# Loading x over all 128 partitions from one queue instead of in 32-partition pieces from two

## The chip, the cores and the metric

The kernel runs on one core of a Trainium2 chip. The metric is the time on the device, in microseconds (us), as the median of several runs. It computes in fp32 with TensorE, by splitting every fp32 operand into a high part and a low part.

## What is computed

The reference, cut to what matters (B = 2048, 32 features of 64 numbers, HID1 = 1024, HID2 = 512, HOF = 64):

```python
gram = jnp.einsum('bnd,bmd->bnm', x, x)
pairs = gram[:, _IU, _JU]                 # the 496 pairs i < j
flat = x.reshape(x.shape[0], -1)          # 2048 numbers a row
h = _batchnorm(jax.nn.relu(flat @ W1 + b1), g1, beta1)
h = _batchnorm(jax.nn.relu(h @ W2 + b2), g2, beta2)
hof = h @ W3 + b3
inter = jnp.concatenate([hof, pairs], axis=1)
return inter @ Wc + bc
```

The batch norms take mean and variance over the whole batch. x is 16 MB, W1 8 MB, W2 2 MB.

## The kernel before

The batch is cut into four tiles of 512 rows (TILES = 4, NT = 512). The contraction over the 2048 numbers of a row runs in 16 k-steps of 128 (KT = 16). W1 is taken in two halves of 512 columns, so all of x is needed twice: the visits v = 1 to 4 of x use W1's first half and, beside it, the pair term (`c_hl`, lines 461 and 462), and the visits V_B = 5 to 8 use the second half. The first tile is worked in two halves of 256 rows, v = 0 and 1, at the start; v = 2, 3, 4 are batch tiles 1, 2, 3; v = 5 (V_B) is batch tile 0 again; v = 6, 7, 8 are tiles 1, 2, 3 again. This text calls "T2" to "T8" the time at which the first turn of visit v = 2 to 8 starts.

A tile of x lies raw in `x_raw`, 128 partitions x 16 groups x 512 numbers, 4.19 MB, and there is only one such buffer. Partition 32 q + j holds quarter q (512 of the 2048 numbers) of rows j*16 + g for the groups g = 0 to 15. VectorE turns it with 16 transposes in blocks of 32x32 (`turn`, line 578), one for each k-step, into `xT` or into a free part of `h1`. For every k-step ScalarE then casts the high part (`hi_of_x`, line 321), VectorE subtracts for the low part (`lo_of_x`, line 589), and TensorE makes three matmuls for each of four column blocks (lines 435 to 437), two more for the pair term. x_hl has four slots, so ScalarE and VectorE run at most four k-steps ahead of TensorE. For the pair term POOL adds the parts up again (line 290) and VectorE multiplies and sums (lines 600 and 607).

W1's pieces (256 KB, one for each k-step, line 224) are cast by ScalarE (line 315) and get their low part on POOL (line 284). In the first half each has its own place; in the second half four staging slots are used in turn, and SP waits for the cast and the low part of piece k-4 before it issues piece k.

Order of work around the change: every engine's list is written by hand. VectorE issues the turns of a visit two at a time within its first eight k-steps (k = 2k+1 and 2k+2), and the turn 0 of the next visit at the last k-step (k = 15) of this one; in the first visit's second half the three first turns of v = 2 come at k = 13 to 15, and the turns of v = 1 come three at a time from k = 12 of v = 0 on. Turn 0 waits for the whole tile of x, and everything behind it on VectorE waits with it, the low parts of the next k-steps among it. A reload of x waits until all 16 turns of the tile before are made (`turned`).

Queues: SP issues W1's first piece, quarters 0 and 1 of x's first half (groups 0 to 7), W1's pieces 1 to 11, quarters 0 and 1 of the other half, W1's pieces 12 to 15, six parameter vectors, 31 rows of Wc (line 244), and then quarters 0 and 1 of every later tile; W1's second half goes between the tile of v = 5 and that of v = 6. ScalarE issues quarters 2 and 3, at fixed places within its own list. A quarter of a tile is one DMA of 1 MB (half a tile: 512 KB): 32 partitions, 2 KB runs. The semaphore waits count 16 for every DMA.

Of the kernel before, what the change touches and what calls it, by code (L numbers as in the profile page):

```python
# [35 lines left out]
P = 128  # L36
# [4 lines left out]
NT = 512  # L41
TILES = B // NT
# [7 lines left out]
HL_SLOTS = 4  # L50
W_STAGE = 4
PROD = 2
BLKS = NT // 32
HB = NT // 2
HALVES = (slice(0, BLKS // 2), slice(BLKS // 2, BLKS))
V_B = TILES + 1
# [3 lines left out]
HALF1_AT = 3 * KT // 4  # L60
C_AT = KT - 6
TURN_HALF = 3
TURNED_EARLY = KT // 2


def build(nc, x, W1, b1, g1, beta1, W2, b2, g2, beta2, W3, b3, Wc, bc, out):
    ctx = ExitStack()
    with ctx:
        def sb(name, shape, dt=FP32):
            return ctx.enter_context(nc.sbuf_tensor(name, shape, dt))  # L70

        def sem(name):
            return ctx.enter_context(nc.semaphore(name))
# [5 lines left out]
        x_raw = sb("x_raw", [P, BLKS, NT])  # L79
# [56 lines left out]
        x_first = sem("x_first")  # L136
        x_loaded = sem("x_loaded")
# [43 lines left out]
        y_ready = sem("y_ready")  # L181
        dve_chain = sem("dve_chain")

        x_v = x.rearrange("(n j g) i d -> n j g (i d)", n=TILES, j=32)
        w1_v = W1.rearrange("(i t e) n -> t i e n", t=KT, e=DK)
        VE = [K2 // 2, K2 // 2] + [1] * M2
        AT_W2 = list(range(TURNED_EARLY + 1, KT, 2))
# [7 lines left out]
        def w_stage(s, k):  # L195

            return h1[:, k // TILES, k % TILES, :] if s == 0 else h1[:, K2 - 2, k % W_STAGE, :]

        def load_x(eng, n, quarters, done, groups=slice(0, BLKS)):

            for q in quarters:
                eng.dma_start(x_raw[32 * q:32 * q + 32, groups, :],
                              x_v[n, :, groups, q * NT:(q + 1) * NT]).then_inc(done, 16)

        def reload_x(eng, v, n, quarters, done=x_loaded, groups=slice(0, BLKS)):
            eng.wait_ge(turned, v * KT)
            load_x(eng, n, quarters, done, groups)

        def row(tiles):
            return tiles.rearrange("p n c -> p (n c)")  # L210
# [6 lines left out]
        @block.sync  # L217
        def _(sp):
            def load_w1(s, k):
                if s:  # L220

                    sp.wait_ge(w_hi, KT + max(k - W_STAGE + 1, 0))
                    sp.wait_ge(w_lo, KT + max(k - W_STAGE + 1, 0))
                sp.dma_start(w_stage(s, k), w1_v[k, :, :, s * HALF:(s + 1) * HALF]).then_inc(w_loaded[k], 16)

            load_w1(0, 0)
            load_x(sp, 0, (0, 1), x_first, HALVES[0])
            for k in range(1, HALF1_AT):
                load_w1(0, k)
            load_x(sp, 0, (0, 1), x_loaded, HALVES[1])  # L230
            for k in range(HALF1_AT, KT):
                load_w1(0, k)
            for i, v in enumerate((b1, g1, beta1)):
                sp.dma_start(par_rows[i * K2:(i + 1) * K2, :],
                             v.rearrange("(m p) -> m p", p=P)).then_inc(par_loaded, 16)
            for i, v in enumerate((b2, g2, beta2)):
                sp.dma_start(par_rows[3 * K2 + i * M2:3 * K2 + (i + 1) * M2, :],
                             v.rearrange("(m p) -> m p", p=P)).then_inc(par_loaded, 16)

            sp.wait_ge(pool_set, 1)  # L240
            for i in range(NF - 1):
                at = HO + i * (2 * NF - i - 1) // 2
                src = Wc[at:at + NF - 1 - i, :].rearrange("a o -> o a").to_broadcast([DK, NF - 1 - i])
                sp.dma_start(c_raw[DK * i:DK * i + DK, i + 1:NF], src).then_inc(c_loaded, 16)
            reload_x(sp, 1, 1, (0, 1), x_first, HALVES[0])
            reload_x(sp, 2, 1, (0, 1), x_loaded, HALVES[1])
            with sp.Fori(2, TILES) as n:
                reload_x(sp, n + 1, n, (0, 1))
            reload_x(sp, V_B, 0, (0, 1))
            sp.wait_ge(c_split, 2)  # L250
            for k in range(KT):
                load_w1(1, k)
            with sp.Fori(1, TILES) as n:
                reload_x(sp, n + V_B, n, (0, 1))

            sp.wait_ge(turned, V_END * KT)
            sp.dma_start(w2_raw, W2.rearrange("(k p) n -> p k n", p=P)).then_inc(w2_loaded, 16)

            sp.wait_ge(x_lo, V_END * KT)
            sp.dma_start(w3, W3.rearrange("(m p) h -> p m h", p=P)).then_inc(l3_loaded, 16)  # L260
            sp.dma_start(wc_b, Wc[0:HO, :].rearrange("a o -> o a").to_broadcast([P, HO])).then_inc(l3_loaded, 16)
            sp.dma_start(b3_b, b3.rearrange("(o a) -> o a", o=1).to_broadcast([P, HO])).then_inc(l3_loaded, 16)
            sp.dma_start(bc_b[:, :], bc.rearrange("(o a) -> o a", o=1).to_broadcast([P, 1])).then_inc(l3_loaded, 16)
            sp.wait_ge(y_ready, TILES)
            sp.dma_start(out.rearrange("(o c) e -> o (c e)", o=1),
                         y_sb.rearrange("o n c -> o (n c)")).then_inc(y_stored, 16)
            sp.wait_ge(y_stored, 16)
# [35 lines left out]

        @block.scalar
        def _(act):
            load_x(act, 0, (2, 3), x_first, HALVES[0])

            act.wait_ge(pool_set, 2)
            act.copy(warm[:, :], ones[:, 0:1])

# [6 lines left out]
            def hi_of_x(v, k, many, cols=slice(0, NT), first=False):  # L317
                act.wait_ge(turned, v * KT + k + 1)
                if not (first and k < HL_SLOTS):
                    act.wait_ge(pe_steps, v * KT + k - HL_SLOTS + 1)  # L320
                act.copy(x_hl[:, k % HL_SLOTS, 0, cols], turned_slot(many, k)[:, cols]).then_inc(x_hi, 1)  # L321
# [40 lines left out]
            def tile1(s, v, n, n_next):  # L362
                many = s == 0
                for k in range(KT):
                    if k == HL_SLOTS - 1:
                        relu1(s, v, n - 1)
                    hi_of_x(v, k, many)
                    if k == TURNED_EARLY + 1 and n_next is not None:
                        reload_x(act, v + 1, n_next, (2, 3))
                    if n_next is None and k == TURNED_EARLY:  # L370
                        root(0)
                    if n_next is None and k in AT_W2:
                        hi_of_w2(AT_W2.index(k))


            for k in range(KT):
                hi_of_w1(0, k)
                if k == TURNED_EARLY - 2:
                    load_x(act, 0, (2, 3), x_loaded, HALVES[1])
                hi_of_x(0, k, True, slice(0, HB), first=True)  # L380
                if k == HALF1_AT + 1:
                    reload_x(act, 1, 1, (2, 3), x_first, HALVES[0])
            for k in range(KT):
                hi_of_x(1, k, True, slice(HB, NT))
                if k == HL_SLOTS + 1:
                    reload_x(act, 2, 1, (2, 3), x_loaded, HALVES[1])
                if k == KT - 2:
                    act.wait_ge(c_built, 2)
                    act.copy(c_hl[:, 0, :], c_full[:, :, :].rearrange("p j e -> p (j e)")).then_inc(c_split, 1)
# [6 lines left out]
            for k in range(KT):  # L396
                if k == HL_SLOTS - 1:
                    relu1(0, V_B, TILES - 1)
                hi_of_w1(1, k)
                hi_of_x(V_B, k, True)  # L400
                if k == TURNED_EARLY + 1:
                    reload_x(act, V_B + 1, 1, (2, 3))
            act.wait_ge(w_lo, 2 * KT)
            with act.Fori(1, TILES - 1) as n:
                tile1(1, n + V_B, n, n + 1)
# [128 lines left out]
        def _(dve):  # L534
# [26 lines left out]
            def turn(v, k, many, half=None, reused=True, pairs_prev=None, new_halves=False):  # L561

                if k == 0:
                    if half == 0:
                        dve.wait_ge(x_first, 64)
                    else:
                        dve.wait_ge(x_loaded, v * 64)
                        if new_halves:
                            dve.wait_ge(x_first, 128)
                if not many and k >= XT_SLOTS:  # L570
                    dve.wait_ge(x_lo, v * KT + k - XT_SLOTS + 1)
                elif reused:
                    dve.wait_ge(x_lo, (v - 1) * KT + (k if many or pairs_prev is not None else k + XT_SLOTS) + 1)
                    if pairs_prev is not None:
                        dve.wait_ge(prod_done, pairs_prev * KT + k + 1)
                g = slice(0, BLKS) if half is None else slice(half * BLKS // 2, (half + 1) * BLKS // 2)
                cols = slice(g.start * 32, g.stop * 32)
                dve.transpose(turned_slot(many, k)[:, cols],  # L578
                              x_raw[:, g, :].rearrange("p b (i d) -> p b i d", d=D)[:, :, :, DK * k:DK * k + DK]
                              ).then_inc(turned, 1)  # L580
# [233 lines left out]
```

## Time and profile before

| | |
|---|---|
| time, median of 3 runs | 500.09 us (499.73 to 501.54) |
| span of the profiled execution | 501.8 us |
| mean granted TensorE clock | 0.996 |
| TensorE busy | 488.4 us, 97% |
| VectorE busy | 339.2 us, 68% |
| ScalarE busy | 160.2 us, 32% |
| POOL busy | 128.6 us, 26% |
| DMA | 44.60 MB, mean 89 GB/s, 23980 packets |

PE is TensorE's matmuls, PEld its weight loads, DVE VectorE, ACT ScalarE, SP the engine that only issues DMAs and waits; "SPq" and "ACTq" are the instructions that the sequencers of SP and ScalarE handle, DMA issues above all. Slices divide the span in 40, each digit being tenths of busy time. Times are from the start of the span unless said otherwise.

### The profile page before, as it was taken

To read this page: it belongs to the slowest core of one execution; us is meant where nothing else is said; L and a number is where in the kernel's file an instruction comes from. 1 tells how busy PE (TensorE), PEld (TensorE's weight loads), DVE (VectorE), ACT (ScalarE), POOL (GpSimd) and SP (SyncE) were. 2 spreads that over 40 slices of the span, in tenths; PEclk is the share of its full clock that TensorE was granted. 3 is DMA by queue.
4 is the path that set the end of the run, shared out by engine and by line. 5 is a ranking of instruction groups with operands and counts; after the bars stand their busy time and mean duration, and the time that the engine had idled before them with its cause. 6 is when DMAs were issued, how large, how long until landed. Compare 5 with 4: busy or idle time off the path is not lost. (4 is left out here: it accounts for less than half of the span.)

```text
span 501.8 us, 7225 instructions
## 1 busy us (share of the span) xinstructions
PE 488.4 (97%) x2312; PEld 406.4 (81%) x2312; DVE 339.2 (68%) x588; ACT 160.2 (32%) x276; POOL 128.6 (26%) x104
## 2 busy tenths in 40 slices
PE   4989999999999999999999999999999999999997
PEld 4989988888888888888887888888888888888882
DVE  0886598579957996689957934742785574542586
ACT  1642341114111311253323222422433373342412
POOL 1780063334444434477990000000000000000000
PEclk9998999999999999999999999999999999999999
DMA  8999303920193009622891084059013000000000
GB/s 195 310 230 201 75 1 67 220 49 1 41 233 63 0 20 247 154 82 72 181 228 23 2 231 105 0 122 212 0 24 143 16 0 1 1 0 0 1 1 1
DMA packets 23980, 44.60 MB, mean 89 GB/s; under 512 B 2413, under 2 KB 2449, under 8 KB 23953
## 3 DMA queue, kind: packets, MB, share of 16 engines
q1 hardware_dynamic: 15442, 27.50, 23.3%
q10 hardware_dynamic: 8512, 16.78, 15.1%
q8 instruction: 13, 0.21, 0.2%
q14 instruction: 13, 0.11, 0.1%
HBM read 44.26 MB, written 0.01 MB: 88 GB/s over the span
## 5 line engine op out<-in xcount | busy, mean ns | idle before, releaser
L435 PE MATMUL ps<-x_hl,w_hl 128*128 128x512 f32 (+1 forms) x576 | 212.5, 369 | 2.5 <-issue 2.3
L437 PE MATMUL ps<-x_hl,w_hl 128*128 128x512 f32 (+1 forms) x576 | 212.1, 368 | 0.0
L436 PE MATMUL ps<-x_hl,w_hl 128*128 128x512 f32 (+1 forms) x576 | 211.1, 367 | 0.0
L435 PEld LDWEIGHTS ps<-x_hl,w_hl 128*128 128x128 f32 x576 | 109.3, 190 | 21.1 <-issue 2.1
L437 PEld LDWEIGHTS ps<-x_hl,w_hl 128*128 128x128 f32 x576 | 109.2, 190 | 18.2
L436 PEld LDWEIGHTS ps<-x_hl,w_hl 128*128 128x128 f32 x576 | 109.3, 190 | 18.1
L321 ACT CAST x_hl<-xT 128x512 fp32r<-128x512 f32 (+1 forms) x96 | 56.0, 585 | 164.4 <-PE ps L437 81.0
L589 DVE TENSOR_TENSOR x_hl<-xT,x_hl 128x512 fp32r<-128x512 f32 (+1 forms) x96 | 66.2, 691 | 51.6 <-ACT x_hl L321 49.4
L578 DVE STREAM_TRANSPOSE xT<-x_raw 128x512 f32<-128x512 f32 (+1 forms) x96 | 58.9, 646 | 22.5 <-DMA x_raw<-in_r_x_dram 22.2
L589 DVE TENSOR_TENSOR x_hl<-h,x_hl 128x512 fp32r<-128x512 f32 (+1 forms) x48 | 37.5, 788 | 35.2 <-ACT x_hl L321 35.1
L290 POOL TENSOR_TENSOR xT<-xT,x_hl 128x512 f32<-128x512 f32 x32 | 41.4, 1294 | 72.5 <-DVE x_hl L589 71.3
L290 POOL TENSOR_TENSOR h<-h,x_hl 128x512 f32<-128x512 f32 x32 | 41.3, 1292 | 45.1 <-DVE x_hl L589 45.1
L321 ACT CAST x_hl<-h 128x512 fp32r<-128x512 f32 (+1 forms) x48 | 26.3, 548 | 81.2 <-PE ps L462 71.7
L435 PE MATMUL ps<-w_hl 128*128 128x512 f32 x128 | 49.9, 390 | 0.0
L284 POOL TENSOR_TENSOR w_hl<-h,w_hl 128x512 fp32r<-128x512 f32 x32 | 45.8, 1445 | 16.0 <-ACT w_hl L315 14.1
L437 PE MATMUL ps<-w_hl 128*128 128x512 f32 x128 | 49.8, 389 | 0.0
L436 PE MATMUL ps<-w_hl 128*128 128x512 f32 x128 | 49.8, 389 | 0.0
L607 DVE TENSOR_TENSOR ps<-ps,pair_prod 128x512 f32<-128x512 f32 x56 | 38.0, 679 | 0.0
L702 DVE TENSOR_TENSOR w_hl<-h,w_hl 128x512 fp32r<-128x512 f32 x32 | 21.2, 688 | 24.8 <-ACT w_hl L352 24.6
L352 ACT CAST w_hl<-h 128x512 fp32r (+1 forms) x32 | 19.1, 618 | 36.7 <-PE ps L437 36.6
L436 PEld LDWEIGHTS ps<-w_hl 128*128 128x128 f32 x128 | 24.0, 188 | 5.0
L435 PEld LDWEIGHTS ps<-w_hl 128*128 128x128 f32 x128 | 24.0, 188 | 5.0
(82 smaller groups left out, 333.2 us busy)
## 6 DMA issues: line engine op xcount, KB each, us to landing
x_raw<-in_r_x_dram SPq DMA_DIRECT2D x12, 1024.0 KB, 11.9
x_raw<-in_r_x_dram ACTq DMA_DIRECT2D x12, 1024.0 KB, 14.8
h<-in_L_rec_W_dram SPq DMA_DIRECT2D x32, 256.0 KB, 11.7
x_raw<-in_r_x_dram ACTq DMA_DIRECT2D x8, 512.0 KB, 11.6
x_raw<-in_r_x_dram SPq DMA_DIRECT2D x8, 512.0 KB, 9.7
x_raw<-in_L_rec_W_dram SPq DMA_DIRECT2D x1, 2048.0 KB, 9.4
xT<-in_L_rec_W_dram SPq DMA_DIRECT2D x1, 128.0 KB, 2.1
xT<-in_L_rec_Wc_dram SPq DMA_DIRECT2D x1, 32.0 KB, 2.9
```

What stands on the lines that cost most here:

```text
L284: pool.tensor_tensor(w_hl[:, k, 1, :], w_stage(s, k), w_hl[:, k, 0, :].bitcast(FP32), ALU.subtract).then_inc(w_lo, 1)
L290: pool.tensor_tensor(turned_slot(True, k), turned_slot(True, k), x_hl[:, k % HL_SLOTS, 1, :].bitcast(FP32), ALU.add).then_inc(x_plus, 1)
L321: act.copy(x_hl[:, k % HL_SLOTS, 0, cols], turned_slot(many, k)[:, cols]).then_inc(x_hi, 1)
L352: act.copy(w_hl[:, K2 + k, 0, :], h1[:, k, n, :]).then_inc(h_hi, 1)
L435: pe.matmul(acc, w_hi_ap, x_hi_ap, start=start, stop=False)
L436: pe.matmul(acc, w_hi_ap, x_lo_ap, start=False, stop=False)
L437: return pe.matmul(acc, w_lo_ap, x_hi_ap, start=False, stop=stop)
L578: dve.transpose(turned_slot(many, k)[:, cols], x_raw[:, g, :].rearrange("p b (i d) -> p b i d", d=D)[:, :, :, DK * k:DK * k + DK]).then_in ...
L589: dve.tensor_tensor(x_hl[:, k % HL_SLOTS, 1, cols], turned_slot(many, k)[:, cols], x_hl[:, k % HL_SLOTS, 0, cols].bitcast(FP32), ALU.subtr ...
L607: dve.tensor_tensor(ps_sum if k < KT - 1 else sum_in[:, n, :], ps_sum, pair_prod[:, k % PROD, :], ALU.add).then_inc(sum_done, 1)
L702: dve.tensor_tensor(w_hl[:, K2 + k, 1, :], h1[:, k, n, :], w_hl[:, K2 + k, 0, :].bitcast(FP32), ALU.subtract).then_inc(h_lo, 1)
```

## The change

x is loaded in pieces of one group g: 32 batch rows, all 128 partitions, 256 KB, so a tile is 16 DMAs instead of 4, and all are issued from SP, at the places where SP issued its two quarters. ScalarE's issues go. A piece is one row of a source view that has the quarter outermost, then j, then 512 numbers; its destination is `x_raw[:, g, :]`. The waits count the new number of DMAs.

```diff
-        x_v = x.rearrange("(n j g) i d -> n j g (i d)", n=TILES, j=32)
+        x_v = x.rearrange("(n j g) (q i) d -> n g q j (i d)", n=TILES, j=32, q=P // 32)
...
-        def load_x(eng, n, quarters, done, groups=slice(0, BLKS)):
-
-            for q in quarters:
-                eng.dma_start(x_raw[32 * q:32 * q + 32, groups, :],
-                              x_v[n, :, groups, q * NT:(q + 1) * NT]).then_inc(done, 16)
-
-        def reload_x(eng, v, n, quarters, done=x_loaded, groups=slice(0, BLKS)):
+        def load_x(eng, n, done, groups=slice(0, BLKS)):
+
+            for g in range(groups.start, groups.stop):
+                eng.dma_start(x_raw[:, g, :], x_v[n, g]).then_inc(done, 16)
+
+        def reload_x(eng, v, n, done=x_loaded, groups=slice(0, BLKS)):
             eng.wait_ge(turned, v * KT)
-            load_x(eng, n, quarters, done, groups)
+            load_x(eng, n, done, groups)
...
             load_w1(0, 0)
-            load_x(sp, 0, (0, 1), x_first, HALVES[0])
+            load_x(sp, 0, x_first, HALVES[0])
             for k in range(1, HALF1_AT):
                 load_w1(0, k)
-            load_x(sp, 0, (0, 1), x_loaded, HALVES[1])
+            load_x(sp, 0, x_loaded, HALVES[1])
             for k in range(HALF1_AT, KT):
                 load_w1(0, k)
...
-            reload_x(sp, 1, 1, (0, 1), x_first, HALVES[0])
-            reload_x(sp, 2, 1, (0, 1), x_loaded, HALVES[1])
+            reload_x(sp, 1, 1, x_first, HALVES[0])
+            reload_x(sp, 2, 1, x_loaded, HALVES[1])
             with sp.Fori(2, TILES) as n:
-                reload_x(sp, n + 1, n, (0, 1))
-            reload_x(sp, V_B, 0, (0, 1))
+                reload_x(sp, n + 1, n)
+            reload_x(sp, V_B, 0)
             sp.wait_ge(c_split, 2)
             for k in range(KT):
                 load_w1(1, k)
             with sp.Fori(1, TILES) as n:
-                reload_x(sp, n + V_B, n, (0, 1))
+                reload_x(sp, n + V_B, n)
...
         @block.scalar
         def _(act):
-            load_x(act, 0, (2, 3), x_first, HALVES[0])
-
...
-                    if k == TURNED_EARLY + 1 and n_next is not None:
-                        reload_x(act, v + 1, n_next, (2, 3))
...
-                        dve.wait_ge(x_first, 64)
+                        dve.wait_ge(x_first, 16 * (BLKS // 2))
+                    elif half == 1:
+                        dve.wait_ge(x_loaded, 16 * (BLKS // 2))
                     else:
-                        dve.wait_ge(x_loaded, v * 64)
+                        dve.wait_ge(x_loaded, (v - 1) * 16 * BLKS)
                         if new_halves:
-                            dve.wait_ge(x_first, 128)
+                            dve.wait_ge(x_first, 16 * BLKS)
```

Four more issues of quarters 2 and 3 on ScalarE's queue go in the same way.

## Rows read from the trace of the kernel before

**Rows 1.** The page: busy time of TensorE, and two rows of the 40 slices.

```profile
PE 488.4 (97%) x2312; PEld 406.4 (81%) x2312; DVE 339.2 (68%) x588; ACT 160.2 (32%) x276; POOL 128.6 (26%) x104
...
PEclk9998999999999999999999999999999999999999
DMA  8999303920193009622891084059013000000000
```

**Rows 2.** Waits of the whole run: engine, line, releaser: us, times, longest.

```profile
DVE xT L578 <- DMA x_raw<-in_r_x_dram: 22.2, 4, 13.9
```

**Rows 3.** Timelines of DVE and PE at the start, and a window's sums with its clock.

```profile
13.88 0.45 DVE L578 STREAM_TRANSPOSE xT<-x_raw 128x256 f32<-128x256 f32 x1 [13.88 <-DMA x_raw<-in_r_x_dram]
...
15.32 0.36 PE L435 MATMUL ps<-x_hl,w_hl 128*128 128x256 f32 x1 [0.44 <-issue]
...
34.98 1.10 DVE L578 STREAM_TRANSPOSE xT<-x_raw 128x256 f32<-128x256 f32 x3 [2.16 <-DMA x_raw<-in_r_x_dram]
...
36.49 0.36 PE L435 MATMUL ps<-x_hl,w_hl 128*128 128x256 f32 x1 [1.90 <-issue]
...
37.40:40.80 3.40, 3.40 (x19) 3.40 (x19) 3.40 (x9) 0.41 (x1) 0.75 (x1) 0.58 1.03 204
```

**Rows 4.** Turns (L578) of visits 2, 3, 4 and 6: durations, first and last start.

```profile
L578 DVE STREAM_TRANSPOSE xT<-x_raw x8: 662/698/705, 58.2 to 68.8; 128x512 f32<-128x512 f32 x8
L578 DVE STREAM_TRANSPOSE h<-x_raw x8: 665/686/703, 69.4 to 81.4; 128x512 f32<-128x512 f32 x8
...
L578 DVE STREAM_TRANSPOSE xT<-x_raw x8: 670/702/705, 106.8 to 120.2; 128x512 f32<-128x512 f32 x8
L578 DVE STREAM_TRANSPOSE h<-x_raw x8: 670/691/710, 120.8 to 133.4; 128x512 f32<-128x512 f32 x8
...
L578 DVE STREAM_TRANSPOSE xT<-x_raw x8: 669/702/704, 158.1 to 171.5; 128x512 f32<-128x512 f32 x8
...
L578 DVE STREAM_TRANSPOSE xT<-x_raw x16: 670/700/712, 266.4 to 288.4; 128x512 f32<-128x512 f32 x16
```

**Rows 5.** The page: DMA packets by size.

```profile
DMA packets 23980, 44.60 MB, mean 89 GB/s; under 512 B 2413, under 2 KB 2449, under 8 KB 23953
```

**Rows 6.** Windows of W1 pieces, both x queues, SP's x alone; last number: GB/s.

```profile
14.00:20.00 6.00, 5.44 (x44) 5.10 (x44) 5.38 (x12) 5.27 (x12) 4.58 (x4) 1.00 1.05 386
26.00:32.00 6.00, 6.00 (x52) 6.00 (x52) 6.00 (x6) 2.51 (x6) 6.00 (x5) 1.00 1.06 268
86.00:90.00 4.00, 4.00 (x19) 3.27 (x18) 2.39 (x4) 0.82 (x2) 1.29 (x1) 1.00 1.06 207
```

**Rows 7.** Line 224 from 211 to 240 us, W1's second half: issue to landing.

```profile
DMA to landing us min/median/max: 3.0/3.0/3.1
```

**Rows 8.** SP's timeline: start, us, line; and line 202's issues on ScalarE's queue.

```profile
1.50 1.20 SPq L202 DMA_DIRECT2D x_raw<-in_r_x_dram  x2
...
11.09 2.50 SPq L202 DMA_DIRECT2D x_raw<-in_r_x_dram  x1
...
17.30 0.54 SPq L234 DMA_DIRECT2D h<-in_L_rec_b_dram  x1
...
19.56 11.20 SPq L244 DMA_DIRECT2D c_raw<-in_L_rec_Wc_dram  x31
...
L202 ACTq DMA_DIRECT2D x_raw<-in_r_x_dram x20: 317/582/717, 0.7 to 334.2; - x20
```

**Rows 9.** Groups by line: count, busy us, mean ns of one (the POOL row: from 211 to 260 us).

```profile
L589 DVE TENSOR_TENSOR x_hl<-xT,x_hl 128x512 fp32r<-128x512 f32 (+1 forms) x96 | 66.2, 691 | 51.6 <-ACT x_hl L321 49.4 <-DVE mv L671 0.4 <-issue 0.2
L607 DVE TENSOR_TENSOR ps<-ps,pair_prod 128x512 f32<-128x512 f32 x56 | 38.0, 679 | 0.0
...
L284 POOL TENSOR_TENSOR w_hl<-h,w_hl 128x512 fp32r<-128x512 f32 x16 | 23.4, 1463 | 1.8 <-issue 1.7
```

**Rows 10.** The chain (start, us), and ScalarE's timeline near visit 8's second step.

```profile
298.65 0.23 PE ps L436
...
363.12 0.62 ACT L321 CAST x_hl<-xT 128x512 fp32r<-128x512 f32 x1 [1.58 <-PE ps L437]
```

More of the change, by code:

```diff
@@ L377, in _ @@
                 hi_of_w1(0, k)
-                if k == TURNED_EARLY - 2:
-                    load_x(act, 0, (2, 3), x_loaded, HALVES[1])
                 hi_of_x(0, k, True, slice(0, HB), first=True)
-                if k == HALF1_AT + 1:
-                    reload_x(act, 1, 1, (2, 3), x_first, HALVES[0])
             for k in range(KT):
                 hi_of_x(1, k, True, slice(HB, NT))
-                if k == HL_SLOTS + 1:
-                    reload_x(act, 2, 1, (2, 3), x_loaded, HALVES[1])
                 if k == KT - 2:
@@ L400, in _ @@
                 hi_of_x(V_B, k, True)
-                if k == TURNED_EARLY + 1:
-                    reload_x(act, V_B + 1, 1, (2, 3))
             act.wait_ge(w_lo, 2 * KT)
```

## The prediction

> **What bounds the kernel now.** I read the page's busy shares and slices first. TensorE is busy 488.4 of 501.8 us, DMA comes in bursts with zeros between them, and the granted clock is full almost everywhere [rows 1]. So a faster load can give back only the few gaps of TensorE, and a slower one costs nothing until it outlasts the time that it has. The waits show how near that is: VectorE, which turns x, waited 22.2 us for x in four places [rows 2]. The first is the start: the first turn waits until 13.88 and the first real matmul starts at 15.32. The second is the other half of batch tile 0, landed at 34.98, with a gap of 1.90 us on TensorE and then 3.4 us at a mean clock of 0.58 (partly at 1.2 GHz instead of 2.4) [rows 3]. After that every tile's first turn comes early enough that TensorE still has three or four k-steps in hand. x_raw holds one tile only, so a reload can start when the sixteen turns of the tile before are done: turns run from 106.8 to 134.1 (133.4 plus 0.7), the next tile's begin at 158.1, and only these 24 us are there for 4.19 MB [rows 4]. That is the slack to watch.
>
> **How many DMA engines take a piece.** The diff changes one thing that its words hide: the source pattern of a piece was 32 rows outermost (j), and is now 4 quarters outermost (q, then j, then 2 KB). What an outermost count does can be counted on the page. Under 512 B there are 2413 packets [rows 5]. Data of that size: W3 512 packets (128 partitions, four runs of 256 B), Wc, b3 and bc 128 each, the masked Wc rows 31x4 = 124, together 1020. The other 1393 are completion writes. If every one of the 115 DMAs ran on 16 engines there would be 1840. With 16 for the 77 whose outermost count is a multiple of 16 (32 W1, 40 x, W2 and the four last ones), 8 and 4 for the three 8-row and three 4-row parameter loads, 4 for the 31 Wc rows and 1 for the output, it is 1232 + 24 + 12 + 124 + 1 = 1393, exactly. So a DMA here runs on as many engines as divide its outermost count. In those small ones both sides count 4; no row has a source of 4 beside a destination of 128. Bounds: 4 engines if the smaller side decides, 16 if the destination does. I take 4, since the packets can only be cut where both sides can be cut, and the W1 loads (source 32 outermost, destination 128) show that the source's own dimension is kept.
>
> The Trainium skill says this outright, in "DMA: Bandwidth & Descriptors", section "Why a DMA increments its semaphore by 16 and not by 1": the number of engines is the largest one up to 16 that divides the slowest dimension of both patterns. By it the sum is the one below; the count above agrees for every DMA of this kernel.
>
> **The price of a tile on four engines.** W1 pieces (128 partitions, 16 engines) move at 386 GB/s, x pieces of 32 partitions from one queue at 207, from both queues at 268 [rows 6]. Packets are 2 KB in all three, so what differs is where they are written. 386/16 is 24.1 GB/s for one engine, four give 96.5: 43.5 us for 4.19 MB. That is the lower bound. The upper one: if the two engines of quarters 0 and 1 (and those of 2 and 3) get in each other's way all the time as the sixteen do on 32 partitions, it is 207/16 x 4 = 51.8 GB/s, 81.1 us. Between them I estimate: with both queues at work an engine writes to one half of the partitions or the other, two sharers meet half of the time, and the rate is lower by 386/268 = 1.44. So a meeting costs about 0.88 of a packet. Two engines that walk through 32 partitions four by four share a place one time in eight if their phases are free: 1 + 0.88/8 = 1.11, so 48.3 us for a tile and 24.15 for a half. I take that.
>
> The skill's "SBUF — State Buffer", section "Door 1: The DMA port swizzle", has the places: sixteen ports, and 32 partitions reach eight of them; partitions 0 to 31 and 32 to 63 share theirs. The 207 against 386 agrees. Read alone it speaks for the change, with 386 GB/s for every piece: that is the first rival.
>
> **What is removed, added, moved.** Removed: 20 issues on ScalarE's queue (0.58 us each [rows 8]), beside TensorE, worth nothing. Added: 128 issues on SP for 20; 16 for a tile at 0.58 are 9.3 us, hidden behind 48 us of data. Moved: quarters 2 and 3 of every tile go from ScalarE's queue to SP's, behind W1 pieces, 37 small loads, and the wait for W1's staging. The new waits of VectorE count the same bytes.
>
> **The sum**, in us from the start. From issue to landing a lone W1 piece takes 3.0 [rows 7], of which 262 KB/386 GB/s = 0.68 is data, so 2.3 is fixed.
> - First half of x: issued at 1.5 [rows 8], 1.5 + 2.3 + 24.15 = 28.0, where 13.9 was.
> - On the four engines W1 pieces 1 to 11 follow (7.5), x's other half (24.15), W1 12 to 15 (2.7): 62.3. TensorE stalls at k = 12 of the first half meanwhile.
> - T2, the turn of tile 1 as a whole: SP has the 31 Wc rows (11.2) and six parameters (2.3, 17.30 to 19.56) to issue first [rows 8]. If its queue never held it back this costs 0, if it is held to the last W1 piece 15.8 with the fixed 2.3. SP was held already (an issue of 2.50 us) but ran ahead: I take 3. T2 = 62.3 + 3 + 48.3 = 113.6 (58.2 before).
> - T3: turning takes 24.0 (58.2 to 82.1), then 2.3 + 48.3: 188.2. T4 and T5: 27.3 of turning [rows 4], 77.9 each; that phase is VectorE's own work (low part 0.69, sum 0.68, the product like it, two turns 1.3, together 3.3 a step [rows 4, 9]) and stays. 344.0.
> - T6: SP may issue the next x only behind W1's sixteenth second-half piece, which needs the POOL part of the twelfth done (four staging slots). TensorE starts 2.9 behind T5, seven steps of 3.3 must pass, then ScalarE's two casts (0.62 each) and POOL's 1.46 [rows 9, 10]: 29.5 with the issue. TensorE has idled for 45 us and I give it the clock loss of rows 3 (1.4; bounds 0 and 3.4). 344.0 + 29.5 + 1.4 + 50.6 = 425.5.
> - T7: 22.7 of turning [rows 4] + 50.6: 498.8. T8: no products now, so VectorE waits for TensorE alone: 2.1 + 4 steps of 12 x 0.23 [rows 10] + lo and two turns 2.0 = 15.2, + 1.4 + 50.6: 566.0.
> - The end: TensorE starts its last tile 2.1 behind T8 (turn, cast, lo). Before, that start was at 360.4 (363.12 less one step) [rows 10], and 141.4 remain to 501.8. With 1.4 for the clock: 710.9. W2's 2.1 MB (5.4 + 2.3 = 7.7 us at the W1 rate) hide behind the tile: they are issued at T8 + 15 and ScalarE asks for them at T8 + 19, with four steps of TensorE in hand.
>
> The profiled execution spans 501.8 us where the median is 500.09; 710.9 x 0.9966 is 709. A tile's load enters eight times (two halves, T2, and T3 to T8), so each microsecond in it is 8 in the end: with 43.5 it is 670, with 81.1 it is 970, and the SP term adds up to 13.
>
> **Rivals.**
> - Sixteen engines take each piece (the destination's 128 decides). Then a half tile takes 5.4 us, x is there at 9.2 instead of 13.9 (-4.7), the gap of 1.90 and its clock loss of 1.4 go, and nothing else can be gained, since TensorE is busy: 501.8 - 8.0 = 493.8, as a median 492. This is the case on the faster side; it decides from the point where a tile loads in under 24 us. For it: the W1 rate of rows 6 is just what 128-partition pieces do. Against it: the count of rows 5.
> - Sixteen engines, but SP's 16 issues for a tile (9.3 us) and its place behind Wc rows eat the gain: 500. The W1 pieces behind them landed with time in hand, so I hold this for unlikely.
> - Four engines in pairs that stay in step, since all four get their work from one instruction and walk through their partitions in the same order: 81.1 us a tile, 970. For it: equal starts. Against: with both queues the rate was 268, not 207, so phases do mix.
>
> **How the numbers follow.** Four engines, mostly out of each other's way (655 to 830): 0.73. Four engines in step (up to 985): 0.12. Sixteen and faster: 0.11. Sixteen and no change: 0.04. The likeliest case's own range is 655 to 830; to hold 8 in 10 it must take in most of the second, so 655 to 985. A measurement of this kernel tells 0.5% from no change. Faster 0.11, same 0.04, slower 0.85.
>
> **What would show it.** The number of packets: 128 x DMAs with 4 completion writes each instead of 40 with 16 make 2285 under 512 B; with 16 writes each it would be 3821. In the slices DMA at 2 or 3 tenths with some 87 GB/s for nearly the whole first 560 us, and no burst over 110 except W1's and W2's. From issue to landing far over 10 us. TensorE at about 488 us busy or a little more, near 69% of the span, with seven gaps of 20 to 40 us that VectorE's turn ends, released by the DMA of x. Turning phases of 24 and 27 us unchanged; where they differ, T3 to T6 were wrong. A first matmul at 29. I am wrong if the small packets come to 3821, or if TensorE's gaps stay under 2 us.

## The result, and the profile after

The changed kernel takes 683.88 us (683.2 to 685.66) where the kernel before takes 500.4 in the same comparison: a ratio of 1.365, with a 95% interval of 1.362 to 1.369. The forecast was 709 with 655 to 985 as the range. Each ratio in this text is estimated from all undisturbed runs of both kernels, so it need not be the quotient of the two medians.

The page after, from its parts 1, 2 and 6, against [rows 1] and [rows 5]:

```profile
span 683.9 us, 7431 instructions
...
PE 508.9 (74%) x2312; PEld 421.7 (62%) x2312; DVE 338.3 (49%) x588; ACT 159.8 (23%) x276; POOL 129.6 (19%) x104
...
PEclk9596976998699959995999559995998599999999
DMA  2732220022002200224222210221022030000000
GB/s 96 203 124 84 101 102 33 18 102 101 26 6 102 102 38 0 97 102 124 77 85 100 102 52 2 98 103 44 17 102 102 24 123 12 0 1 0 0 1 0
DMA packets 23852, 44.60 MB, mean 65 GB/s; under 512 B 2285, under 2 KB 2321, under 8 KB 23825
```

The same 44.60 MB move, but where x moves alone, the slices stand at 102 GB/s and the 16 DMA engines at two tenths of their time, a good quarter in the windows below. Packets under 512 B are 2285, exactly the number that four completion writes for each of 128 x DMAs make (2413 - 640 + 512). Who pays is in the waits, first rows of the whole run, against [rows 2]:

```profile
DVE xT L567 <- DMA x_raw<-in_r_x_dram: 195.7, 8, 33.4
ACT x_hl L318 <- DVE xT L567: 169.3, 13, 36.6
```

VectorE waited 195.7 us for x instead of 22.2. TensorE's busy time grew by 20.5 us as well, with the same 2312 matmuls: it is the clock, which falls in every long gap (the 5s and 6s in its row). So the span's 182.1 us more are 161.6 of TensorE idle and 20.5 of slower matmuls.

The turns of visits 3 to 8, against [rows 4] (line 567 is line 578 of before; in the changed kernel L578 is the low part, `lo_of_x`):

```profile
L567 DVE STREAM_TRANSPOSE xT<-x_raw x8: 670/700/712, 176.7 to 188.4; 128x512 f32<-128x512 f32 x8
L567 DVE STREAM_TRANSPOSE h<-x_raw x8: 668/690/704, 189.0 to 201.7; 128x512 f32<-128x512 f32 x8
...
L567 DVE STREAM_TRANSPOSE xT<-x_raw x8: 668/700/712, 246.4 to 258.4; 128x512 f32<-128x512 f32 x8
...
L567 DVE STREAM_TRANSPOSE xT<-x_raw x8: 664/696/712, 317.6 to 331.6; 128x512 f32<-128x512 f32 x8
L567 DVE STREAM_TRANSPOSE h<-x_raw x8: 664/683/702, 332.2 to 345.3; 128x512 f32<-128x512 f32 x8
...
L567 DVE STREAM_TRANSPOSE xT<-x_raw x16: 670/700/721, 402.9 to 424.8; 128x512 f32<-128x512 f32 x16
L567 DVE STREAM_TRANSPOSE xT<-x_raw x16: 670/704/711, 469.7 to 489.9; 128x512 f32<-128x512 f32 x16
L567 DVE STREAM_TRANSPOSE xT<-x_raw x16: 669/704/711, 534.7 to 554.7; 128x512 f32<-128x512 f32 x16
```

A last turn at 201.7 ends at 202.4, and the next tile's first is at 246.4: 44.0 us of load, where the kernel before has 24.0 from 134.1 to 158.1. Windows in which only x moves, the last three numbers being the clock, the share of the 16 DMA engines and GB/s, against [rows 6]:

```profile
140.00:160.00 20.00, 20.00 (x89) 16.36 (x88) 9.65 (x16) 3.12 (x5) 7.38 (x6) 1.00 0.27 102
215.00:230.00 15.00, 15.00 (x67) 12.29 (x66) 6.98 (x11) 1.87 (x3) 5.17 (x4) 1.00 0.27 103
```

A share of 0.27 where both kinds of 16-engine pieces show 1.05 or 1.06: four engines' worth of time, not sixteen.

### The profile page after: what moved, and what is told of

Same layout as the page of the kernel before. It is cut to its first block and busy times, and to the rows that moved or that the text cites. A ratio compares the mean times of both kernels' runs of the same rounds, so it can differ in the third digit from the quotient of the medians.

```text
span 683.9 us, 7431 instructions
## 1 busy us (share of the span) xinstructions
PE 508.9 (74%) x2312; PEld 421.7 (62%) x2312; DVE 338.3 (49%) x588; ACT 159.8 (23%) x276; POOL 129.6 (19%) x104
## 2 busy tenths in 40 slices
DMA packets 23852, 44.60 MB, mean 65 GB/s; under 512 B 2285, under 2 KB 2321, under 8 KB 23825
## 5 line engine op out<-in xcount | busy, mean ns | idle before, releaser
L422 PE MATMUL ps<-x_hl,w_hl 128*128 128x512 f32 (+1 forms) x576 | 221.0, 384 | 87.5 <-ACT h L329 38.1
L424 PE MATMUL ps<-x_hl,w_hl 128*128 128x512 f32 (+1 forms) x576 | 218.7, 380 | 0.0
L423 PE MATMUL ps<-x_hl,w_hl 128*128 128x512 f32 (+1 forms) x576 | 218.6, 379 | 0.0
L422 PEld LDWEIGHTS ps<-x_hl,w_hl 128*128 128x128 f32 x576 | 115.5, 201 | 107.9 <-ACT h L329 38.9
L567 DVE STREAM_TRANSPOSE xT<-x_raw 128x512 f32<-128x512 f32 (+1 forms) x96 | 58.9, 646 | 195.8 <-DMA x_raw<-in_r_x_dram 195.7
L423 PEld LDWEIGHTS ps<-x_hl,w_hl 128*128 128x128 f32 x576 | 115.5, 201 | 19.1
L424 PEld LDWEIGHTS ps<-x_hl,w_hl 128*128 128x128 f32 x576 | 115.1, 200 | 19.5
L578 DVE TENSOR_TENSOR x_hl<-xT,x_hl 128x512 fp32r<-128x512 f32 (+1 forms) x96 | 67.2, 701 | 48.3 <-ACT x_hl L318 47.0
L448 PE MATMUL ps<-x_hl,c_hl 128*128 128x512 f32 x64 | 26.8, 419 | 80.5 <-DVE pair_prod L589 80.5
L448 PEld LDWEIGHTS ps<-x_hl,c_hl 128*128 128x128 f32 x64 | 12.5, 195 | 84.7 <-DVE pair_prod L589 82.2
L578 DVE TENSOR_TENSOR x_hl<-h,x_hl 128x512 fp32r<-128x512 f32 (+1 forms) x48 | 36.5, 760 | 48.6 <-ACT x_hl L318 48.5
L312 ACT CAST w_hl<-h 128x512 fp32r<-128x512 f32 x32 | 19.7, 617 | 38.3 <-DMA h<-in_L_rec_W_dram 38.3
```

Of the source, the lines that this page charges most:

```text
L312: act.copy(w_hl[:, k, 0, :], w_stage(s, k)).then_inc(w_hi, 1)
L422: pe.matmul(acc, w_hi_ap, x_hi_ap, start=start, stop=False)
L423: pe.matmul(acc, w_hi_ap, x_lo_ap, start=False, stop=False)
L424: return pe.matmul(acc, w_lo_ap, x_hi_ap, start=False, stop=stop)
L448: pe.matmul(ps[4 + k % 2][:, :], c_hl[:, 0, :], hi, start=True, stop=False)
L567: dve.transpose(turned_slot(many, k)[:, cols], x_raw[:, g, :].rearrange("p b (i d) -> p b i d", d=D)[:, :, :, DK * k:DK * k + DK]).then_in ...
```

## The experiments

**Theory and rivals.** Theory "engines": a DMA runs on as many engines as divide its outermost count, 4 here, and 102 GB/s is what they give. Rivals: the single queue, the small pieces, and the place (128 partitions in one piece). Four runs separate them; a fifth puts the pieces on two queues.

**The queue alone** (q1_quarters_sp): the kernel before, with all four quarters issued by SP and none by ScalarE.

```diff
-            load_x(sp, 0, (0, 1), x_first, HALVES[0])
+            load_x(sp, 0, (0, 1, 2, 3), x_first, HALVES[0])
...
-            load_x(act, 0, (2, 3), x_first, HALVES[0])
```

The other places change in the same way.

> The move of the queue alone: the quarters of before (32 partitions, 1 MB, outermost count 32), all four issued by SP, none by ScalarE. Theory 'engines' (the source's outermost count of 4 confines a piece to 4 DMA engines, 102 GB/s): 16 engines work here, a tile moves at the 207 GB/s of one queue's 32-partition pieces, 20.3 us and 2.3 fixed, against the 24 us that a tile has, so 500 to 508 us. Rival 'queue' (everything in one queue, behind W1's pieces and 37 small loads, is what costs): most of the 183 us, 640 or more.

Measured: 511.9 us against 501.2, ratio 1.021 (1.018 to 1.024). The queue is not the 183 us, but it is more than I gave it. In the trace one gap on TensorE stands out. TensorE's, SP's and VectorE's timelines, and two windows:

```profile
275.19 0.79 PE L449 MATMUL ps<-x_hl,c_hl 128*128 128x512 f32 x1 [8.58 <-DVE pair_prod L588]
...
248.91 3.65 SPq L202 DMA_DIRECT2D x_raw<-in_r_x_dram  x4
...
272.31 0.71 DVE L566 STREAM_TRANSPOSE xT<-x_raw 128x512 f32<-128x512 f32 x1 [11.80 <-DMA x_raw<-in_r_x_dram]
...
82.00:92.00 10.00, 10.00 (x45) 8.20 (x44) 6.37 (x11) 1.86 (x3) 3.96 (x4) 1.00 0.98 203
268.00:278.00 10.00, 2.81 (x7) 2.23 (x8) 5.46 (x9) 1.99 (x4) 0.00 (x0) 0.55 0.26 51
```

It is the tile of visit 6, which SP issues at 248.91 only, behind W1's staged pieces, at the rate of one queue; in the kernel before, ScalarE had issued half of it at 239.85. VectorE's product, named as releaser, stands behind the turn at 272.31, which waited for x. Then the clock is low for some us too (0.55 from 268 to 278 us). My expectation left this place out.

**Small pieces** (q2_narrow256): the changed kernel, 16 DMAs of 256 KB a tile from SP as before, but of 32 partitions by 4 groups.

```diff
-            for g in range(groups.start, groups.stop):
-                eng.dma_start(x_raw[:, g, :], x_v[n, g]).then_inc(done, 16)
+            for g in range(groups.start, groups.stop, 4):
+                for q in range(4):
+                    eng.dma_start(x_raw[32 * q:32 * q + 32, g:g + 4, :],
+                                  x_v[n, :, g:g + 4, q * NT:(q + 1) * NT]).then_inc(done, 16)
```

> The changed kernel with the same 16 DMAs of 256 KB a tile, all from SP, but each of 32 partitions x 4 groups, outermost count 32. Theory 'engines': 16 completion writes for each x DMA again (3821 packets under 512 B), 207 GB/s, 500 to 508 us. Rival 'small pieces' (16 issues a tile and a completion between pieces cost): stays near 684 us.

Measured: 510.24 us, ratio 1.019 (1.016 to 1.021), with 3821 packets under 512 B. Same queue, same number of DMAs, same bytes in each as in the changed kernel, and 174 us less. That leaves only the shape. The small pieces cost nothing against the quarters of 1 MB (511.9), and they moved faster than I had expected, at 232 GB/s:

```profile
82.00:92.00 10.00, 10.00 (x46) 8.17 (x45) 6.19 (x11) 1.86 (x3) 4.25 (x4) 1.00 1.07 232
```

**Outermost count 128** (q3_outer128): the changed kernel with another source view.

```diff
-        x_v = x.rearrange("(n j g) (q i) d -> n g q j (i d)", n=TILES, j=32, q=P // 32)
+        x_v = x.rearrange("(n p r) (q i) d -> n r q p (i d)", n=TILES, r=4, q=4)
...
-                eng.dma_start(x_raw[:, g, :], x_v[n, g]).then_inc(done, 16)
+                eng.dma_start(x_raw[:, g, :], x_v[n, g // 4, g % 4]).then_inc(done, 16)
```

> The changed kernel with only the source view changed: 128 partitions, 256 KB, SP alone, but the source's outermost count is 128 (rows), not 4 (quarters). The rows land on other partitions, so the output is not the reference's; bytes, DMAs and all work behind them are the same. Theory 'engines': 16 engines, 3821 packets under 512 B, about 386 GB/s, a tile in 11 us, and the gap at the start goes: 492 to 495 us. Rival 'place' (writing all 128 partitions in one small piece is slow): near 684 us.

Measured: 496.49 us, ratio 0.992 (0.990 to 0.994). The clearest pair of the study: destination, size, number and queue are those of the changed kernel, and another source view, with 128 outermost instead of 4, makes 187 us. From its page, the first turn, a window of W1 and x, and one of x alone:

```profile
DMA packets 25388, 44.60 MB, mean 90 GB/s; under 512 B 3821, under 2 KB 3857, under 8 KB 25361
...
10.76 0.45 DVE L567 STREAM_TRANSPOSE xT<-x_raw 128x256 f32<-128x256 f32 x1 [10.76 <-DMA x_raw<-in_r_x_dram]
...
16.00:22.00 6.00, 6.00 (x53) 6.00 (x52) 6.00 (x13) 4.15 (x11) 6.00 (x5) 1.00 1.05 386
78.00:86.00 8.00, 8.00 (x37) 6.52 (x36) 4.19 (x8) 1.86 (x3) 3.15 (x3) 1.00 0.98 329
```

The start is 3.1 us earlier than in [rows 3] and the gap and the low clock at 35 us are gone. The view also changes the distance between a piece's rows. That does not make an engine faster: 329 GB/s are 20.6 for each of sixteen, where four engines at the old distance give 25.5 each. The gain is in their number.

**Outermost count 2** (q4_outer2): each piece in two of 64 partitions.

```diff
-                eng.dma_start(x_raw[:, g, :], x_v[n, g]).then_inc(done, 16)
+                for h in range(2):
+                    eng.dma_start(x_raw[64 * h:64 * h + 64, g, :],
+                                  x_v[n, g, 2 * h:2 * h + 2]).then_inc(done, 16)
```

> The changed kernel with each piece cut in two of 64 partitions, so that the source's outermost count is 2. Theory 'engines': 2 engines, half of 102 GB/s, a tile in 83 us instead of 41.7; a tile's time enters eight times, so 684 + 8 x 41 = 1010 us (990 to 1030); packets under 512 B 2285 again (256 DMAs x 2 completion writes). Rival (the piece's size or its number of issues sets the rate, 32 issues x 0.6 us = 19 us a tile): under 750 us.

Measured: 1012.5 us, ratio 2.021 (2.014 to 2.027). A window in which only x moves:

```profile
240.00:290.00 50.00, 5.14 (x23) 3.90 (x21) 0.00 (x0) 0.00 (x0) 0.00 (x0) 0.59 0.13 51
```

Half the engines' share (0.13), half the rate (51), and the time that the rule "a tile's load enters eight times" gives, within 3 us. The steps bear it out: T3 and T4 come 108.3 and 110.9 us behind the step before, 41 more than the 67.5 and 69.7 of the changed kernel.

**Wide pieces, two queues** (q5_wide_two): the changed kernel's pieces, the even groups from SP and the odd ones from ScalarE at its old places.

```diff
-            for q in quarters:
-                eng.dma_start(x_raw[32 * q:32 * q + 32, groups, :],
-                              x_v[n, :, groups, q * NT:(q + 1) * NT]).then_inc(done, 16)
+            for g in range(groups.start + quarters[0] // 2, groups.stop, 2):
+                eng.dma_start(x_raw[:, g, :], x_v[n, g]).then_inc(done, 16)
```

The edit is against the kernel before; the source view and the counts that VectorE waits for are those of the changed kernel.

> The pieces of the changed kernel (128 partitions, 256 KB, outermost count 4), but from two queues again: SP issues the even groups, ScalarE the odd ones at the places where it issued quarters before. Theory 'engines': both queues end on the same four DMA engines, so 102 GB/s and 41.7 us a tile stay; ScalarE's issues sit at fixed places in its list and may start some us late or early: 675 to 695 us. Rival (one queue is the limit): the two queues add up, 204 GB/s, a tile in 21 us, about 500 to 515 us.

Measured: 681.9 us, ratio 1.361 (1.351 to 1.370). A window of x, the issues on ScalarE's queue in it (min, median and max in ns), and the queues:

```profile
144.00:154.00 10.00, 0.00 (x0) 0.00 (x0) 0.00 (x0) 0.00 (x0) 0.00 (x0) 0.50 0.26 102
...
L202 ACTq DMA_DIRECT2D x_raw<-in_r_x_dram x3: 4845/4850/4932, 143.2 to 153.3; - x3
...
q1 hardware_dynamic: 15378, 27.50, 11.9%
q10 hardware_dynamic: 8448, 16.78, 6.6%
```

Two queues, and the rate is the same 102 GB/s at a share of 0.26: both share the same four engines. An issue takes ScalarE 4.85 us there, twice the 2.47 of a queue that has the engines to itself (the run with ScalarE's 16 pieces, below).

**Who shares a place** (q7_narrow_alternate): as in the run with small pieces, quarters in the order 0, 2, 1, 3.

```diff
-                for q in range(4):
+                for q in (0, 2, 1, 3):
```

> 32 partitions x 4 groups, 256 KB, 16 engines, SP alone, as in the run with 0, 1, 2, 3, but the quarters go in the order 0, 2, 1, 3, so that neighbouring pieces lie on different halves of the partitions. Theory 'sharers fall out of step' (the changed kernel's four engines run at 25 GB/s each although two pairs write to shared places): the rate rises from 207 towards 386 GB/s, 498 to 505 us where the order 0, 1, 2, 3 gave 510.2. Rival 'in step' (engines take a piece together): still 207 GB/s, 510 us.

Measured: 508.78 us, ratio 1.014 (1.008 to 1.020), where the order 0, 1, 2, 3 had 1.019 (1.016 to 1.021). In the window of above:

```profile
82.00:92.00 10.00, 10.00 (x46) 8.17 (x45) 6.19 (x11) 1.86 (x3) 4.05 (x4) 1.00 1.06 243
```

243 GB/s against 232: a little, far from 386. The intervals of the two times overlap, so the time tells nothing; why the order helps so little stays open.

**The tile behind W1** (q8_after_act_v6): the changed kernel, with the 16 pieces of visit 6's tile issued by ScalarE.

```diff
-            with sp.Fori(1, TILES) as n:
+            with sp.Fori(2, TILES) as n:
                 reload_x(sp, n + V_B, n)
...
                 hi_of_x(V_B, k, True)
+                if k == TURNED_EARLY + 1:
+                    reload_x(act, V_B + 1, 1)
```

> The changed kernel with one tile's 16 pieces (that of visit 6) issued by ScalarE at k = 9 of visit 5 instead of by SP behind W1's sixteenth staged piece. In the changed kernel the sixteen turns of visit 5 were done at 346.0 and SP issued the tile only at 357.9, since POOL makes W1's low parts in turn with the pair term's sums, one of each in 3.2 to 3.7 us. Theory: the load starts up to 11 us earlier, the first turn of visit 6 comes at 393 to 397 instead of 402.9, less what W1's last pieces lose on the shared four engines, and the end moves by the same: 683.9 - 6 to 10 = 674 to 678 us. Rival (W1's last pieces now wait behind x and hold visit 5 as long): 682 to 690 us.

Measured: 685.59 us, ratio 1.369 (1.364 to 1.374): no gain. But not for the rival's reason. ScalarE's timeline, and its issues (min, median and max in ns):

```profile
347.53 35.04 ACTq L202 DMA_DIRECT2D x_raw<-in_r_x_dram  x16
382.67 0.62 ACT L312 CAST w_hl<-h 128x512 fp32r<-128x512 f32 x1 [34.54 <-issue]
...
L202 ACTq DMA_DIRECT2D x_raw<-in_r_x_dram x16: 541/2473/4425, 347.5 to 380.1; - x16
```

The first four issues take 1.2 us or less each, later ones 2.5 us in the median, the time in which four engines move a piece. So it looks as if an issue waits for room in its queue; no run varies how much room there is. On ScalarE the casts wait behind the issues: 35 us without one. Visit 5 stands still in that time, and x goes to a tile that nobody can turn yet.

**Two loads moved** (q6_before_earlier): the kernel before, with ScalarE's quarters of batch tile 0's other half issued earlier, and the whole tile of visit 6 issued by ScalarE.

```diff
-            with sp.Fori(1, TILES) as n:
+            with sp.Fori(2, TILES) as n:
...
-                if k == TURNED_EARLY - 2:
+                if k == 2:
...
-                    reload_x(act, V_B + 1, 1, (2, 3))
+                    reload_x(act, V_B + 1, 1, (0, 1, 2, 3))
```

> The kernel before with two loads moved: ScalarE issues its two quarters of batch tile 0's other half at k = 2 instead of k = 6 (they landed at 34.96 and held the turn of 34.98), and all four quarters of the tile of visit 6 from ScalarE at its place, so that none waits behind W1's staged pieces (SP's issue came at 250.45, the turn at 266.45 with a gap of 1.15 us on TensorE). Theory: the gap of 1.90, its clock loss of 1.4 and the gap of 1.15 go: 501.2 - 4.4 = 496.8 us. Rival: the start moves 8.4 MB in 35 us and is bound by the rate of 32-partition pieces, so W1's pieces come later instead and nothing is won: 500 to 502 us.

Measured: 499.22 us against 500.16, ratio 0.996 (0.994 to 0.998). The expected 496.8 was missed: the gain is 1 to 3 us by the interval, and the next run, which moves the same two loads and crosses the quarters, shows none, so a gain from the moves is not firmly shown. The gap of visit 6 is gone; at the start a gap stays:

```profile
14.79 0.36 PE L435 MATMUL ps<-x_hl,w_hl 128*128 128x256 f32 x1 [1.38 <-ACT x_hl L321]
```

Another of 1.26 us follows at 32.6, without the low clock behind it.

**The same, crossed** (q9_earlier_crossed): as the last one, with quarters 0 and 2 on SP, 3 and 1 on ScalarE.

```diff
-            load_x(sp, 0, (0, 1), x_first, HALVES[0])
+            load_x(sp, 0, (0, 2), x_first, HALVES[0])
...
-            load_x(act, 0, (2, 3), x_first, HALVES[0])
+            load_x(act, 0, (3, 1), x_first, HALVES[0])
```

> The kernel before with the two loads moved as in the run that gave 499.2, and the quarters dealt so that each queue's neighbouring pieces lie on different halves of the partitions (SP 0 and 2, ScalarE 3 and 1). With one queue the order 0, 2, 1, 3 gave 243 GB/s where 0, 1, 2, 3 gave 232. Theory: x's first half is there 1 us earlier and the gaps at the start shrink, 497 to 498.5 us. Rival: TensorE is busy anyway and the rate of two queues is no better crossed: 499 to 500 us.

Measured: 502.13 us, ratio 1.000 (0.998 to 1.003). No gain, and the theory missed: the first half of x is no earlier (first turn at 14.13, 13.35 without crossing).

## Why the prediction was right, and where it was not

**What bounds the kernel.** Right: x's load had 24 us a tile, it now takes 44, and the difference is TensorE's idle time, which ends behind the turn that waits for x.

**Four engines.** Right, from the count of packets: 1393 completion writes before told of 16, 8 and 4 engines, and 2285 small packets after are the forecast number. What stood open there, a source of 4 beside a destination of 128, is shown: with the same destination, an outermost count of 128 in the source gives 3821 small packets and 496.49 us, 4 gives 683.88, and with 64 partitions 2 gives 1012.5.

**The price of a tile.** This is the term that was mis-sized. I took 48.3 us: four engines at 24.1 GB/s, and 1.11 for meetings of those that share a place. Measured are 102 to 103 GB/s, 41.0 us for 4.19 MB; with the fixed part it is 44.0 to 45.3 from the last turn of a tile to the first of the next, where the sum had 50.6. Both parts were off. Four engines alone give 25.6 GB/s each, a little more than sixteen together; and while x moves alone there is no price for meetings to be seen. The lower bound of 43.5 was itself above the truth. What sixteen engines do on 32 partitions (207 GB/s) did not carry over to two.

The price of a meeting had no ground either. It came from the 268 GB/s of [rows 6], which I read as x from both queues. But SP's quarters of x (issued at 10.0 and 11.1) had landed at 24.1 and 27.3. What moves for nearly all of that window, from 26 to 32 us, is ScalarE's quarters beside W1's last pieces, for which ScalarE still waits. Where both queues move x and nothing else, from 138 to 144 us (SP's second quarter lands at 148.0, ScalarE's two later), the kernel before shows little more than the 207 of one queue:

```profile
29.41 0.62 ACT L315 CAST w_hl<-h 128x512 fp32r<-128x512 f32 x1 [1.48 <-DMA h<-in_L_rec_W_dram]
...
138.00:144.00 6.00, 6.00 (x28) 4.92 (x27) 3.45 (x6) 1.20 (x2) 2.58 (x2) 1.00 1.07 213
```

So the 1.11 rests on a misread row, and so does the argument against engines in step, the largest case beside the forecast with 0.12. That this case did not occur was not foreseen for a sound reason: that part of the forecast was luck.

**The steps**, each measured from the one before:

| | forecast | measured | cause of the difference |
|---|---|---|---|
| first half of x | 28.0 | 29.3 | rate -4, W1 beside it +5 |
| T2, from 0 | 113.6 | 109.2 | tile's load |
| T3 | +74.6 | +67.5 | load -5, turning -2 |
| T4 | +77.9 | +69.7 | load -7, turning -2 |
| T5 | +77.9 | +71.2 | load -5, turning -1 |
| T6 | +81.5 | +85.3 | load -6, W1's staging and the restart +9 |
| T7 | +73.3 | +66.8 | load |
| T8 | +67.2 | +65.0 | load -6, restart +4 |
| end | +144.9 | +149.2 | restart |
| span | 710.9 | 683.9 | |

**The first half of x.** At 102 GB/s it would have been there at 24.4 (1.5 + 2.3 + 20.6). It came at 29.3, and before that W1's pieces ran beside it:

```profile
20.00:26.00 6.00, 0.00 (x0) 0.00 (x0) 0.00 (x0) 0.00 (x0) 0.00 (x0) 0.50 1.06 255
```

All sixteen engines are busy, and move 15.9 GB/s each. The faster engines and this delay nearly cancel, which is why the step looks right. Why the two kinds of pieces move slower together stays open.

Two further terms missed the other way. **T6.** I let W1's last staged piece wait for TensorE's seventh step, 29.5 us behind T5 (30.9 with the clock). It came at 39.4:

```profile
319.01 1.27 POOL L283 TENSOR_TENSOR w_hl<-h,w_hl 128x512 fp32r<-128x512 f32 x1 [21.79 <-ACT w_hl L312]
320.91 1.27 POOL L289 TENSOR_TENSOR xT<-xT,x_hl 128x512 f32<-128x512 f32 x1 [0.62 <-DVE x_hl L578]
322.14 1.29 POOL L283 TENSOR_TENSOR w_hl<-h,w_hl 128x512 fp32r<-128x512 f32 x1
...
355.22 1.73 POOL L283 TENSOR_TENSOR w_hl<-h,w_hl 128x512 fp32r<-128x512 f32 x1
```

```profile
357.02 0.54 SPq L223 DMA_DIRECT2D h<-in_L_rec_W_dram  x1
357.90 2.12 SPq L202 DMA_DIRECT2D x_raw<-in_r_x_dram  x3
```

These are POOL's and SP's timelines in visit 5. POOL makes one low part of W1 (line 283) and one sum of the pair term (line 289) in turn, and the sum waits for VectorE's low part of the same step. The twelfth part starts at 355.22, 36.2 us behind the first: 3.3 us each. SP sends the sixteenth piece right behind its end. I had followed the piece through ScalarE and TensorE, where it is seven steps, and left POOL's own list out, where it is eleven. The load could have started at 346.0, when the turns were done.

The path that I did follow was late as well. TensorE's timeline and two stretches of ScalarE's:

```profile
321.48 0.79 PE L448 MATMUL ps<-x_hl,c_hl 128*128 128x512 f32 x1 [17.90 <-DVE pair_prod L589]
...
327.92 0.69 ACT L329 ACTIVATE h<-ps,par 128x512 f32<-128x512 f32 x1 [0.65 <-PE ps L449]
...
350.46 0.63 ACT L318 CAST x_hl<-h 128x512 fp32r<-128x512 f32 x1 [2.07 <-PE ps L449]
350.99 0.62 ACT L312 CAST w_hl<-h 128x512 fp32r<-128x512 f32 x1
```

When the turn of T5 at last ran, TensorE still had visit 4's last k-step to make, at half the clock (0.50 from 318 to 326 us). It ended at 327.9, 10.3 us behind T5, where I let visit 5 start 2.9 behind it. Seven steps later ScalarE's twelfth cast starts at 350.99, about 7 us later than in my sum. POOL's list then adds 3.6, from that cast's end at 351.6 to 355.22. So on this path about 6 of the 9 us are the restart, beyond the 1.4 that I allowed for the clock, and the rest is POOL's order. POOL's own path goes at 3.3 us a step from T5 on, so it would probably have been late without the restart too; no run separates the two.

**T8 and the end.** I let TensorE start 2.1 us behind the turn and gave each restart 1.4 us for the clock, the loss behind one short gap in [rows 3]. Behind a gap of 18 us both are more. ScalarE's and TensorE's timelines, the window from the end of visit 8's first low part on, and the next one:

```profile
538.53 2.42 ACT L329 ACTIVATE h<-ps,par 128x512 f32<-128x512 f32 x4
...
539.27 0.80 PE L422 MATMUL ps<-x_hl,w_hl 128*128 128x512 f32 x1 [18.24 <-ACT h L329]
...
536.80:545.20 8.40, 5.93 (x14) 4.73 (x15) 7.47 (x15) 4.40 (x8) 0.00 (x0) 0.50 0.00 1
546.00:552.00 6.00, 6.00 (x28) 4.92 (x27) 5.24 (x10) 1.25 (x2) 0.00 (x0) 1.00 0.00 1
```

The low part is ready at 536.75, 2.1 us behind T8 as forecast, but TensorE starts only at 539.27. It waits for four activations of visit 7's sums (line 329), which ScalarE's list has behind its third cast, and that cast waits for a turn. That wait, 2.5 us, was not in the sum. Then TensorE works 5.9 us at 1.2 GHz, which is 3.0 us lost where I took 1.4, within my bound of 3.4. The two make 4.1 of the 4.3 us by which the end was late. Before T8 it is the same (TensorE starts 4.7 us behind T7, and VectorE's turning takes 20.9 us against 15.2 + 1.4).

The miss of 27.0 us in the span is the sum of these: about -40 by the load (5 to 7 in each of six tiles, 4 ahead of T2), -5 by turning phases of 22.3 to 25.9 us where the sum had 24.0 and 27.3, +9 by W1's staging and the restart ahead of it, +9 by the restarts of visits 7 and 8. Errors of both signs made the total look nearer than its terms are.

**The signs.** The small packets came as forecast. The turning phases were to stay at 24 and 27 us and did not quite; the cause was not looked for. TensorE was busy 508.9 us, not 488 or a little more, so its share is 74% and not 69%. Six of the seven gaps before T2 to T8 are 16 to 20 us long, shorter than the 20 to 40 named, and the one before T6 is 30.2.

**SP's queue.** I allowed 3 us for SP being held back ahead of the reload for visit 2, which put that issue at 63.0. It came at 64.16, behind the 31 Wc rows:

```profile
53.69 10.42 SPq L243 DMA_DIRECT2D c_raw<-in_L_rec_Wc_dram  x31
64.16 2.41 SPq L202 DMA_DIRECT2D x_raw<-in_r_x_dram  x4
```

**The rivals.** "Sixteen engines" is not what the kernel does, but q3_outer128 shows its time: 496.49 against my 492. That a tile in under 24 us costs nothing holds there for all tiles. In q1_quarters_sp and q2_narrow256 it holds for all but that of visit 6, which starts late behind W1's staged pieces; I had written such a loss off for SP's place in the queue, and it is 9 to 11 us, by gaps of 6.4 and 8.6 us on TensorE and the low clock behind them.

**Two rules and the traces.** The Trainium skill's rule that the engine count divides the slowest dimension of both patterns ("DMA: Bandwidth & Descriptors", section "Why a DMA increments its semaphore by 16 and not by 1") agrees with the packet counts of the changed kernel and of the five runs that tell shapes, queues and outermost counts apart. Its port map ("SBUF — State Buffer", section "Door 1: The DMA port swizzle") agrees with 386 against 207 GB/s. By it quarters 0 and 1 lie on the same ports; at 25.5 GB/s each the two engines that write them show no loss.

## What to carry to other kernels

Before reshaping a DMA, write down the outermost count of its source and of its destination. In these runs a piece ran on as many engines, up to sixteen, as divide the source's count (128, 32, 4 and 2 were run), and a wider destination was worth nothing while the source began with a 4. No run made the destination's count the smaller one. The completion writes in the page's packet count tell the number of engines without any experiment. Count also what a load shares its queue with: an issue that takes as long as a piece moves holds every instruction behind it, which on SP are other loads and on ScalarE were casts, 35 us without one. And where an engine restarts behind a stall, follow every list that it needs, not only the one that carries the data: POOL's order before T6 and ScalarE's activations behind T7 and T8 were missing from the sum here.

## What was not expected

- The four engines of a 128-partition piece run at 102 to 103 GB/s, the two of a 64-partition piece at 51: 25.5 GB/s each. Sixteen engines give 24.1 each on 128 partitions, and 13 each on 32 partitions from one queue.
- Small pieces of 32 partitions from one queue moved at 232 GB/s, quarters of 1 MB at 203, with the same engines. The cause was not looked for.
- While x and W1 move together in the changed kernel, sixteen busy engines move 255 GB/s, where W1 and x reach 386 in the run with outermost count 128.
- Issues of the changed kernel's pieces are quick (about 0.6 us at 64.16) for four pieces and then take as long as a piece moves, 2.47 us in the median.
- After a gap of 18 us TensorE worked 5.9 us at 1.2 GHz before the full clock came back, where behind the short gap in [rows 3] it was 3.4 us at a mean of 0.58.
